# One-hot tiles by a spreading DMA and a compare on VectorE, in place of transposes on TensorE, in a graph attention kernel

## The chip, the cores and the metric

The kernel runs on one core of one Trainium2 chip. The time is that of the device, in microseconds (us), from one launch; the median of several runs is given. A profile is one execution recorded by the hardware profiler.

## What is computed

One layer of a graph transformer over 6250 nodes with 256 features. The input is normalized, then three parts follow: an attention over the edges of the graph, a linear attention over all nodes with a feed-forward part, and, after another normalization, a mixture of eight experts. The part that the change touches is the first. Cut to what matters:

```python
q = jnp.tanh(x @ Wq + bq)            # 25 features a node
k = x @ Wk + bk
w = jnp.sum(q[s] * k[d], axis=1) / d_k   # one score for each of 206250 edges
wmax = jax.ops.segment_max(w, d, num_segments=N)
ew = jnp.exp(w - wmax[d])
denom = jax.ops.segment_sum(ew, d, num_segments=N)
alpha = ew / denom[d]
out = jax.ops.segment_sum(alpha[:, None] * x[s], d, num_segments=N)
```

`s` and `d` are the source and the destination of each edge. The edges are sorted by destination.

## The kernel before, in words

**Blocks, chunks and groups.** The nodes are cut into 49 blocks of 128 (`NB`). The sorted edges are cut into tiles of 128, one edge per partition. A block of nodes takes the 36 tiles (`CH`) from the first one that holds an edge of it; where a block has more, a branch handles further chunks (`further_chunks`; it has no work for these inputs). The 36 tiles are worked on in 6 groups of 6 (`NG`, `GT`), and for the weights and the aggregation in 9 groups of 4 (`NP`, `PT`).

**The edge part of a block.** GpSimd gathers, with one indirect DMA per tile (L542), the row of the source node of each edge: features, a one, and q. For each tile VectorE makes a mask (`one_mask`, L1162) with edges on the partitions and the 128 nodes of the block along the columns: 0 where the edge's destination is that node, and minus 2 to the power of 100 elsewhere. The mask serves three ends. On VectorE it is added to the scores for the running maximum (L1186, L1188). On ScalarE the weights are its exponential with a bias per edge (L642). And TensorE needs it the other way round, with nodes on the partitions and edges along the columns, as a one-hot matrix: `turn_mask` transposes the six masks of a group on TensorE (L788) into PSUM, and `onehots` on ScalarE (L629) evacuates them, 128x768, as zeros and ones into `onehot`. With the one-hot tiles TensorE hands each edge the key of its destination (`keys`, L799, three bf16 parts of the key), VectorE multiplies it with the gathered q and adds up (L1176, L1179), and when the maximum of each node is known (L1198, `turn_max` L805, `shift` L1202 to L1210), TensorE hands each edge its node's maximum through the same one-hot tiles (`spread_max`, L810). VectorE turns that into the bias of the exponential (L1215, L1216). `aggregate` (L826) then adds the weighted rows up in PSUM.

**The dense part of a block.** Query features (L882, ScalarE L663 and L667, VectorE L1311), attention (L889, L1318 to L1328), its transposes (L868), the output product (L902), a first norm (`norm_1`, from L1332), transposes (L868), the feed-forward products (L913, L920), the second and third norm in one piece (`norm_2_3`, from L1345), transposes, the router (L930, L1355, L678, L1360 on) and the experts (L940, L686, L847, and L1274 for the sums). The last two of the four pairs of experts of a block are finished one step later (`late_parts`: `y2`, `y3` on TensorE, `s2`, `s3` on VectorE).

**The order of the work.** Each engine works its instructions off in order. The pipeline is written out by hand: in step s the aggregation of block s, the dense part of block s - 1, the late experts of block s - 2 and the edge part up to the bias of block s + 1 (its "front") are woven together. `ORDER` (L62) names the stages; each engine goes through the same list and runs those that it has a part in:

```python
ORDER = """xt t0 q qphi w0 y2 w1 e0 s2 att y3 w2 s3 a0 attT nb t1 k0 e1 w3 a1 o w4 t2 a2 w5 e2 a3 w6 a4 c x1T w7 t3
           e3 k1 f1a k2 f1b k3 f2a t4 f2b e4 a5 w8 a6 a7 a8 t5 e5 mg k4 xmT lg h0 rt h1 k5 h2 y0 cT mx h3 mt cb2 s0
           y1 s1 me""".split()
```

`t0` to `t5` are the transposes of the masks on TensorE, `e0` to `e5` the evacuations on ScalarE, `k0` to `k5` the key products on TensorE and the scores on VectorE, `w` the weights on ScalarE, `a` the aggregation, `me` the spread of the maximum on TensorE and the bias on VectorE. `f2b` on VectorE is the whole of `norm_2_3`. `AHEAD` and `FIRST` are the orders of the start, in which the keys and values of the linear attention are summed over all blocks besides (`kv_step`). The masks of VectorE stand in gaps of this order (`rest`, `ahead`, `nb`), made up to two blocks ahead.

**The queue of SP.** In each step SP waits for the bias of the front (`eb`) and loads the edges' sources and destinations for block s + 2 (L413, L414); stores the result of block s - 2 when its last expert sum is done (L478); loads keys (L450) and own rows (L456) for s + 2; and when the first expert sum (`s0`) of block s - 1 is done, loads three blocks of rows for the dense part (L459, L462, L463).

**Waits that matter here.** The attention's transposes wait for the attention and for the last sum of the late experts (`s3`, L896). `a0` waits for `s2`. `k1` to `k5` wait until the score bank has been read by L1176 of the group before. `onehot` exists once, so a new block's one-hot tiles can be made only after `spread_max` of the block before has read them.

Of the kernel before, what the change touches and what calls it, by code (L numbers as in the profile page):

```python
# [11 lines left out]
I32 = mybir.dt.int32  # L12
U32 = mybir.dt.uint32
ALU = mybir.AluOpType
# [3 lines left out]
P = 128  # L18
# [4 lines left out]
EDGES = 206250  # L23
# [19 lines left out]
XC = 7  # L43
# [9 lines left out]
STATS = [(0,), (1, 2), (3, 4), (5, 6)]  # L53
XW = NB // XC

# [56 lines left out]
def graph_block(nc, xpad, src_t, dst_t, dst_n, rowvec, kvvec, qkvec, colvec, wqk, wq, wkv, wo, w1, w2, rw, ew1, ew2, eb2, out):  # L112
    ctx = ExitStack()
    with ctx:
# [16 lines left out]
        knode = nc.dram_tensor("node_keys", (P, NB, 3 * SM), BF16).ap()  # L131
        tile_rng = nc.dram_tensor("tile_range", (2, NT), F32).ap()
# [12 lines left out]
        onehot = sb("onehot_t", [P, CH, P], BF16)  # L145
        wgt = sb("weights", [P, RING * PT, P])
# [51 lines left out]
        i_down, i_up = iotas[:, 0:NT], iotas[:, NT:2 * NT]  # L198

# [52 lines left out]
        s_fload, s_kvload, s_wload, s_xload, s_dn = sem("first_weights_loaded"), sem("kv_weights_loaded"), sem("weights_loaded"), [sem(f"x_loaded{i}") for i in range(XC)], sem("dst_tiles_loaded")  # L252
# [5 lines left out]
        s_more, s_sum, s_total = sem("further_counted"), sem("further_summed"), sem("further_total_ready")  # L258
        s_kvz, s_kvm = sem("kv_zeroed"), sem("kv_blocks_ready")

        s_rows, s_cols, s_hit = sem("row_ends_ready"), sem("range_cols_ready"), sem("tiles_compared")
        s_kvzero = sem("kv_bank_zeroed")
# [13 lines left out]
        def graph_signals(tag, places):  # L276
# [4 lines left out]
                "gat": {i: [sem(f"{tag}_rows_gathered{i}_{g}") for g in range(NG)] for i in places},  # L281
                "far": sig(f"{tag}_far_mask_ready", NG),
                "tr": sig(f"{tag}_mask_transposed", NG),
# [16 lines left out]
        M = graph_signals("m", (0, 1))  # L300
        V = graph_signals("v", (2,))
# [76 lines left out]
        def _(sp):  # L378
            sp.dma_start(dn[:, :, :], dst_n).then_inc(s_dn, 16)

            def load_x_part(i):
                sp.dma_start(nrow[:, i * XW:(i + 1) * XW, 0:D],
                             xpad[i * XW * P:(i + 1) * XW * P, :].rearrange("(b p) d -> p b d", p=P)).then_inc(s_xload[i], 16)

            for i in range(3):
                load_x_part(i)
# [3 lines left out]
            for i in range(3, XC):  # L390
                load_x_part(i)
# [17 lines left out]
            def load_edges(s, place, G, extra=0):  # L409
# [4 lines left out]
                sp.dma_start(dst_i[:, place, :], dst_t[:, bass.ds(tile, CH)]).then_inc(G["idx"][place], 16)  # L414

# [49 lines left out]
            def further(k, b, c):  # L465
                load_edges(b, 2, V, (c + 1) * CH)
                sp.dma_start(kcur[:, 0, :], knode[:, bass.ds(b, 1), :].rearrange("p b k -> p (b k)")).then_inc(V["key"][2], 16)
# [12 lines left out]
            def step(s, par):  # L480
                if s + 2 < NB:
                    load(s + 2, par)
# [17 lines left out]

            further_chunks(sp, further, lambda b: sp.nop(), keys_and_state)
            sp.wait_ge(f_ks, 16)
# [14 lines left out]
        def _(pool):  # L517
# [7 lines left out]
            nc.gpsimd.memset(nrow[:, :, C1:C1 + 1], 1.0).then_inc(s_rows, 1)  # L525
            nc.gpsimd.memset(nrow[:, :, CQ + SM:ROW], 0.0).then_inc(s_rows, 1)
# [43 lines left out]
        def _(act):  # L570
# [7 lines left out]
            act.wait_ge(s_rows, 2)  # L578

            def f_norm(j):  # L580
                blocks = PAIRS[j]
                act.wait_ge(f_rstd, 1 + next(i for i, g in enumerate(STATS) if blocks[-1] < (g[-1] + 1) * XW))
# [62 lines left out]

            def front_parts(f):
                return {f"e{g}": (lambda g=g: onehots(f, M, g)) for g in range(NG)}
# [54 lines left out]
            def further(k, b, c):  # L702
                for g in range(NG):
                    onehots(k, V, g)
# [790 lines left out]
```

## Time and profile before

| | us |
|---|---|
| median of 3 runs | 2642.49 (2639.51 to 2645.24) |
| the profiled execution, its own time | 2642.09 |
| its span, first to last instruction | 2640.3 |
| TensorE busy | 2538.4 (96%) |
| VectorE busy | 2096.9 (79%) |
| GpSimd busy | 1710.1 (65%) |
| ScalarE busy | 1449.0 (55%) |
| mean share of the 16 DMA engines, indirect gathers | 36.3% |

The mean granted TensorE clock is 0.994 of full speed. In the rows below, PE is TensorE's matmuls, DVE is VectorE, ACT ScalarE, POOL GpSimd, SP the engine that issues most DMAs, and SPq its queue. A number such as L788 is a line of the kernel. Busy time adds up the spans of an engine's instructions; it does not say what was waited for. The chain of waits goes back from the last instruction, at each step to what released it, so that its pieces fill the time without gaps. In a timeline the square brackets give how long the engine had been idle ahead of an instruction, and for whom.

### The profile page before, as it was taken

Reading aid. Unit: us, or ns where it says so; the run is one execution under the profiler, and the core shown is the slowest. Engines: PE = TensorE matmul, PEld = TensorE weight load, DVE = VectorE, ACT = ScalarE, POOL = GpSimd, SP = SyncE. Lnnn points to the kernel's source line nnn. Section 1 sums busy time; section 2 is a strip of 40 time slices with the busy share of each in tenths; the row PEclk is TensorE's granted clock in tenths of the full one; section 3 lists DMA queues with packets and bytes.
Section 4 is the critical chain, followed back from the end, with each engine's and each line's share of the span. In section 5 each row is a group of like instructions: output and inputs, shape, how many; then the busy total and the mean of one; then the engine's idle time right before and its main releaser. Section 6 shows DMA issues by size and latency. Waiting matters only on the chain.

```text
span 2640.3 us, 60229 instructions
## 1 busy us (share of the span) xinstructions
PE 2538.4 (96%) x21564; PEld 2232.1 (85%) x21565; DVE 2096.9 (79%) x8538; ACT 1449.0 (55%) x4100; POOL 1710.1 (65%) x1779
## 2 busy tenths in 40 slices
PE   6788999999999999999999999999999999999997
PEld 6555888888888888888888888888888888888886
DVE  6545788888888888888888888888888888888864
ACT  5344655655555556556565555565565565555653
POOL 0473577677776776776776777777777767777600
PEclk9999999999999999999999999999999999999998
DMA  9773344444444444444444444444444444444500
GB/s 264 251 226 105 99 123 129 122 123 129 120 124 128 120 125 126 122 129 122 124 128 120 124 129 118 125 127 121 126 125 125 128 120 124 131 117 125 123 9 5
DMA packets 170895, 333.84 MB, mean 126 GB/s; under 512 B 55896, under 2 KB 112608, under 8 KB 170080
## 3 DMA queue, kind: packets, MB, share of 16 engines
q0 software_dynamic: 84768, 256.61, 36.3%
q1 hardware_dynamic: 77856, 58.48, 7.4%
q10 hardware_dynamic: 7968, 14.83, 1.9%
q8 instruction: 174, 2.85, 0.4%
q14 instruction: 129, 1.06, 0.1%
HBM read 308.86 MB, written 20.93 MB: 125 GB/s over the span
## 4 chain that ended last, share of the span: by engine, by line
PE 90%; ACT 4%; DVE 3%; DMA 2%; issue 1%; SPq 0%; DVEq 0%; ACTq 0%
PE bank_agg L826 29%; PE bank_d L940 14%; PE bank_d L913 7%; PE bank_d L920 7%; PE bank_d L847 6%; PE bank_scores L799 4%; PE bank_t L788 4%; PE bank_agg L847 4%; PE bank_d L778 2%; PE bank_d L882 2%; PE bank_max L810 2%; PE bank_d L902 2%; ACT onehot_t L629 1%; PE bank_d L889 1%; PE bank_d L740 1%; DMA block_x<-xn_turned 1%
## 5 line engine op out<-in xcount | busy, mean ns | idle before, releaser
L542 POOL DMA_INDIRECT gathered_rows<-node_table,src_idx x1764 | 1704.4, 966 | 734.0 <-issue 553.4
L826 PE MATMUL bank_agg<-gathered_rows,weights 128*128 128x257 f32 x3528 | 806.6, 383 | 0.0
L826 PEld LDWEIGHTS bank_agg<-gathered_rows,weights 128*128 128x128 f32 x3528 | 664.3, 191 | 91.4 <-issue 2.4
L642 ACT ACTIVATE weights<-far_mask,exp_bias 128x128 f32<-128x128 bf16 x1764 | 554.4, 388 | 227.9 <-PE bank_agg L826 227.9
L1188 DVE SCALAR_TENSOR_TENSOR max_partial<-far_mask,scores,max_partial 128x128 f32<-128x128 bf16 x1470 | 409.5, 347 | 8.4
L629 ACT ACTIVATE onehot_t<-bank_t 128x768 bf16<-128x768 bf16 x294 | 234.9, 800 | 280.5 <-PE bank_t L788 280.5
L940 PE MATMUL bank_d<-xn_t,w_expert 128*128 128x128 f32 x3136 | 385.4, 279 | 0.0
L1162 DVE TENSOR_SCALAR far_mask<-iota_b,dst_local 128x128 bf16<-128x128 bf16 x1764 | 378.2, 266 | 5.5 <-DVE dst_local L1149 0.3
L940 PEld LDWEIGHTS bank_d<-xn_t,w_expert 128*128 128x128 f32 x3136 | 364.3, 193 | 6.6
L686 ACT ACTIVATE h_ff<-bank_d,col_vectors 128x128 f32<-128x128 f32 x588 | 162.9, 378 | 79.2 <-PE bank_d L940 78.6
L913 PE MATMUL bank_d<-xn_t,w_ff 128*128 128x128 f32 x1568 | 200.0, 281 | 0.9 <-ACT xn_t L657 0.9
L920 PE MATMUL bank_d<-w_ff,h_ff 128*128 128x256 f32 x784 | 191.4, 387 | 0.0
L847 PE MATMUL bank_d<-w_expert,h_ff 128*128 128x256 f32 x784 | 185.3, 379 | 0.0
L913 PEld LDWEIGHTS bank_d<-xn_t,w_ff 128*128 128x128 f32 x1568 | 183.8, 193 | 1.6 <-ACT xn_t L657 1.6
L799 PE MATMUL bank_scores<-block_keys,onehot_t 128*128 128x25 bf16 x5292 | 178.5, 174 | 0.0
L799 PEld LDWEIGHTS bank_scores<-block_keys,onehot_t 128*128 128x128 bf16 x5292 | 171.3, 96 | 8.1 <-issue 6.3
L788 PE MATMUL bank_t<-ident_b,far_mask 128*128 128x128 bf16 x1764 | 147.6, 220 | 20.9 <-DVE far_mask L1162 19.9
L788 PEld LDWEIGHTS bank_t<-ident_b,far_mask 128*128 128x128 bf16 x1764 | 119.6, 98 | 45.0 <-DVE far_mask L1162 23.4
L672 ACT ACTIVATE h_ff<-bank_d,col_vectors 128x128 f32<-128x128 f32 x392 | 112.0, 368 | 81.4 <-PE bank_d L913 81.4
L847 PEld LDWEIGHTS bank_d<-w_expert,h_ff 128*128 128x128 f32 x784 | 141.5, 190 | 15.2
L920 PEld LDWEIGHTS bank_d<-w_ff,h_ff 128*128 128x128 f32 x784 | 141.3, 190 | 15.3
L1264 DVE TENSOR_SCALAR ln_small<-ln_small 128x1 f32<-128x1 f32 x441 | 120.2, 273 | 11.0
(196 smaller groups left out, 3128.8 us busy)
## 6 DMA issues: line engine op xcount, KB each, us to landing
gathered_rows<-node_table,src_idx POOLq DMA_INDIRECT x1764, 3.1
own_rows<-node_table SPq DMA_DIRECT2D x49, 128.5 KB, 2.1
gathered_rows<-in_xpad SPq DMA_DIRECT2D x7, 896.0 KB, 10.8
block_x<-xn_turned SPq DMA_DIRECT2D x49, 128.0 KB, 2.9
xn_t_loaded<-xn_turned SPq DMA_DIRECT2D x49, 128.0 KB, 2.2
block_x<-in_xpad SPq DMA_DIRECT2D x49, 128.0 KB, 2.9
block_x<-node_table SPq DMA_DIRECT2D x49, 128.0 KB, 3.2
out<-result SPq DMA_DIRECT2D x49, 128.0 KB, 2.6
```

The costliest lines, as they stand in the source:

```text
L542: nc.gpsimd.indirect_dma_start(out=rows[:, par, j, :], out_offset=None, in_=table, in_offset=bass.IndirectOffsetOnAxis(ap=src_i[:, place, ...
L629: nc.scalar.activation(onehot[:, g * GT:(g + 1) * GT, :], b_t[g % 2][:, :, :], ACT.Identity, bias=1.0, scale=1.0 / BIG).then_inc(G["oh"][0 ...
L642: ins = nc.scalar.activation(wgt[:, j % (RING * PT), :], farm[:, par, j, :], ACT.Exp, bias=ebias[:, par, j:j + 1])
L788: ins = pe.transpose(b_t[g % 2][:, j, :], farm[:, par, g * GT + j, :], identb[:, :])
L799: ins = pe.matmul(b_s[:, j * SM:(j + 1) * SM], onehot[:, g * GT + j, :], kcur[:, par, a * SM:(a + 1) * SM], start=(a == 0), stop=(a == 2))
L826: ins = pe.matmul(b_a[:, 0:AGG], wgt[:, j % (RING * PT), :], rows[:, par, j, 0:AGG], start=(j == 0), stop=(j == CH - 1))
L847: ins = pe.matmul(b_y[p][:, e * D:(e + 1) * D], hex_[p][:, e, m, :], s_e2[:, 2 * p + e, m, :], start=(m == 0), stop=(m == 1))
L913: ins = pe.matmul(b_d[1 + half][:, m % 4 * P:(m % 4 + 1) * P], s_w1[:, c, m * P:(m + 1) * P], xt[:, c, :], start=(c == 0), stop=(c == 1))
L920: ins = pe.matmul(b_d[0][:, 0:D], hff[:, m, :], s_w2[:, m, :], start=(m == 0), stop=(m == FC - 1))
L940: ins = pe.matmul(b_d[1 + p % 2][:, (2 * e + m) * P:(2 * e + m + 1) * P], s_e1[:, 2 * p + e, c, m * P:(m + 1) * P], xt[:, c, :], start=(c ...
L1162: return v.tensor_scalar(farm[:, par, j, :], iota_b[:, :], dloc[:, j:j + 1], -BIG, ALU.not_equal, ALU.mult)
L1188: ins = v.scalar_tensor_tensor(mx[:, k, :], farm[:, par, j, :], score[:, j:j + 1], mx[:, k, :], ALU.add, ALU.max)
```

## The change

The destinations, padded, are stored once to DRAM as one row of int16 (`dst_row`): GpSimd narrows the int32 tile that the start loads anyway and stores it. In each step SP waits until `spread_max` of block s is done, reads the first tile of block s + 1 from the control row, and issues six DMAs; each brings the destinations of a group of six tiles (768 values) to all 128 partitions, into the bytes of `onehot` itself, seen as int16. VectorE compares each group in one operation with the node numbers of the block, one per partition (`node_id`), and writes bf16 ones and zeros over the same bytes. `turn_mask` on TensorE and `onehots` on ScalarE are gone. `ORDER` is not changed: VectorE now runs `e0` to `e5` at the places where ScalarE did, and `t0` to `t5` are empty. The mask itself is still made as before. Besides, the seven loads of x at the start are four, and a few semaphores are merged. In the branch of the further chunks the same is done with one semaphore for all groups.

```diff
+        dst_row = nc.dram_tensor("dst_row", (1, NT * P), I16).ap()
+        spread = onehot[:, :, :].rearrange("p a b -> p (a b)").bitcast(I16)
+        node_id = sb("node_id", [P, NB])
+        dst16 = farm[:, :, :, :].rearrange("p a b c -> p (a b c)").bitcast(I16)[:, 4 * NT:5 * NT]
...
+            def spread_dst(s, G, extra=0):
+                lo = sp.value_load(ctl[0:1, bass.ds(s, 1)], min_val=0, max_val=EDGES // P)
+                for g in range(NG):
+                    edge = nc.s_assert_within((lo + (extra + g * GT)) * P, 0, (NT - GT) * P, skip_runtime_bounds_check_because=(
+                        "a chunk starts at one of its block's tiles, before the padding"))
+                    sp.dma_start(spread[:, g * GT * P:(g + 1) * GT * P],
+                                 dst_row[0:1, bass.ds(edge, GT * P)].broadcast_to([P, GT * P])).then_inc(G["dst"][g], 16)
...
             def step(s, par):
+                if s + 1 < NB:
+
+                    sp.wait_ge(M["me"][0], at(M["me"], s))
+                    spread_dst(s + 1, M)
                 if s + 2 < NB:
                     load(s + 2, par)
...
+            sp.wait_ge(s_d16_w, 16)
             further_chunks(sp, further, lambda b: sp.nop(), keys_and_state)
+            spread_dst(0, M)
...
+            pool.wait_ge(s_dn, 16)
+            nc.gpsimd.tensor_copy(dst16, dn[:, :, :].rearrange("p a b -> p (a b)")).then_inc(s_d16, 1)
+            pool.wait_ge(s_d16, 1)
+            pool.dma_start(dst_row.rearrange("a (p c) -> (a p) c", p=P), dst16).then_inc(s_d16_w, 16)
...
-            def onehots(s, G, g):
-                act.wait_ge(G["tr"][0], at(G["tr"], s, g + 1))
-
-                nc.scalar.activation(onehot[:, g * GT:(g + 1) * GT, :], b_t[g % 2][:, :, :], ACT.Identity,
-                                     bias=1.0, scale=1.0 / BIG).then_inc(G["oh"][0], 1)
...
-            def turn_mask(s, par, G, g):
-                pe.wait_ge(G["far"][0], at(G["far"], s, g + 1))
-                if g >= 2:
-
-                    pe.wait_ge(G["oh"][0], at(G["oh"], s, g - 1))
-                for j in range(GT):
-                    ins = pe.transpose(b_t[g % 2][:, j, :], farm[:, par, g * GT + j, :], identb[:, :])
-                ins.then_inc(G["tr"][0], 1)
...
+            v.tensor_scalar(cols[:, 7:8], coli[:, 0:1], 1.0 / P, None, ALU.mult)
+            v.tensor_scalar(node_id[:, :], i_up[:, 0:NB], float(P), float(-P), ALU.mult, ALU.add)
+            v.tensor_scalar(node_id[:, :], node_id[:, :], cols[:, 7:8], 1.0, ALU.add, ALU.mult)
...
+                def compare(g):
+                    dve.wait_ge(G["dst"][g], s * G["dst_landed"] + G["dst_landed"])
+                    if G is V:
+                        fence(dve)
+                    v.tensor_scalar(onehot[:, g * GT:(g + 1) * GT, :].rearrange("p a b -> p (a b)"),
+                                    spread[:, g * GT * P:(g + 1) * GT * P], node, None, ALU.is_equal).then_inc(G["oh"][0], 1)
...
+                parts.update({f"e{g}": (lambda g=g: compare(g)) for g in range(NG)})
```

## Rows read from the trace of the kernel before

**Rows 1.** The page: busy time of the engines, and the transposes' group (xcount | busy us, mean ns | idle)

```profile
PE 2538.4 (96%) x21564; PEld 2232.1 (85%) x21565; DVE 2096.9 (79%) x8538; ACT 1449.0 (55%) x4100; POOL 1710.1 (65%) x1779
...
L788 PE MATMUL bank_t<-ident_b,far_mask 128*128 128x128 bf16 x1764 | 147.6, 220 | 20.9 <-DVE far_mask L1162 19.9
```

**Rows 2.** The chain of waits, 1300 to 1349 us: start us, us, what

```profile
1302.45 0.45 PE bank_scores L799 x18
...
1309.17 6.93 PE bank_agg L826 x32
1316.10 0.35 PE bank_t L788 x6
...
1317.62 0.61 PE bank_d L930 x4
...
1331.47 0.36 PE bank_t L788 x6
...
1338.76 0.22 PE bank_d L868 x2
...
1342.45 0.34 PE bank_t L788 x6
...
1348.04 0.22 PE bank_d L868 x2
```

**Rows 3.** Timeline of VectorE, 1300 to 1360 us: start us, us, line, [idle before <-releaser]

```profile
1300.60 0.31 DVE L1176 TENSOR_TENSOR score_products<-bank_scores,gathered_rows 128x150 f32<-128x150 f32 x1 [0.65 <-PE bank_scores L799]
...
1309.21 0.42 DVE L1345 TENSOR_TENSOR block_rows<-bank_d,block_rows 128x256 f32<-128x256 f32 x1 [1.58 <-PE bank_d L920]
...
1316.38 0.48 DVE L1229 SCALAR_TENSOR_TENSOR aggregate<-own_rows,softmax_cols,bank_agg 128x257 f32<-128x257 f32 x1
...
1319.20 0.16 DVE L1355 TENSOR_REDUCE router_small<-bank_d 128x1 f32<-128x8 f32 x1
...
1334.54 1.00 DVE L1274 SCALAR_TENSOR_TENSOR block_rows<-bank_agg,router,block_rows 128x256 f32<-128x256 f32 x2
...
1337.13 0.48 DVE L1274 SCALAR_TENSOR_TENSOR block_rows<-bank_d,router,block_rows 128x256 f32<-128x256 f32 x1 [0.30 <-PE bank_d L847]
...
1338.17 2.04 DVE L1162 TENSOR_SCALAR far_mask<-iota_b,dst_local 128x128 bf16<-128x128 bf16 x12
...
1342.49 0.42 DVE L1332 TENSOR_TENSOR block_rows<-bank_d,block_rows 128x256 f32<-128x256 f32 x1 [0.40 <-PE bank_d L902]
...
1346.11 0.48 DVE L1334 SCALAR_TENSOR_TENSOR block_rows<-block_rows,ln_small,row_vectors 128x256 f32<-128x256 f32 x1
...
1348.01 0.43 DVE L1341 TENSOR_TENSOR block_rows<-block_rows,row_vectors 128x256 f32<-128x256 f32 x1
```

**Rows 4.** Groups of VectorE by line and form: xcount | busy us, mean ns | idle

```profile
L1162 DVE TENSOR_SCALAR far_mask<-iota_b,dst_local 128x128 bf16<-128x128 bf16 x1764 | 378.2, 266 | 5.5 <-DVE dst_local L1149 0.3
...
L1186 DVE TENSOR_SCALAR max_partial<-far_mask,scores 128x128 f32<-128x128 bf16 x294 | 62.6, 283 | 1.7
...
L1030 DVE TENSOR_REDUCE gathered_rows<-onehot_t 128x13 f32<-128x1664 int32 x1 | 1.9, 1889 | 4.0 <-DMA onehot_t<-in_dst_n 4.0
```

**Rows 5.** Timeline of SP's queue, around 750 us and in the step of rows 3

```profile
749.35 0.33 SPq L459 DMA_DIRECT2D xn_t_loaded<-xn_turned  x1
...
750.20 0.43 SPq L463 DMA_DIRECT2D block_x<-node_table  x1
751.52 0.34 SPq L413 DMA_DIRECT2D src_idx<-in_src_t  x1
...
1330.93 0.33 SPq L459 DMA_DIRECT2D xn_t_loaded<-xn_turned  x1
```

**Rows 6.** DMA issues of the whole run: xcount, KB each, median us to landing

```profile
xn_t_loaded<-xn_turned SPq DMA_DIRECT2D x49, 128.0 KB, 2.2
...
block_x<-node_table SPq DMA_DIRECT2D x49, 128.0 KB, 3.2
```

**Rows 7.** Timeline of GpSimd: the first gather of a block

```profile
1342.37 0.94 POOL L542 DMA_INDIRECT gathered_rows<-node_table,src_idx  x1 [2.94 <-PE bank_agg L826]
```

More of the change, by code:

```diff
@@ L12 @@
 I32 = mybir.dt.int32
+I16 = mybir.dt.int16
 U32 = mybir.dt.uint32
@@ L42 @@
 D_CHAIN = 57
-XC = 7
 BIG = float(2.0 ** 100)
@@ L274, in graph_block, with grouped, graph_signals @@
         v_copy = sem("v_state_copied")
-        def graph_signals(tag, places):
+        def grouped(name, apart):
+            return [sem(f"{name}_{g}") for g in range(NG)] if apart else [sem(name)] * NG
+        def graph_signals(tag, places, apart):
             return {
@@ L389, in _ @@
             sp.dma_start(tile_rng[1].rearrange("(p c) -> p c", p=P), t_tmp[:, TPP:2 * TPP]).then_inc(s_rng_w, 16)
-            for i in range(3, XC):
+            for i in range(2, len(LOADS)):
                 load_x_part(i)
@@ L576, in _ @@
             load_weights(((s_wqk, wqk), (fq, qkvec.broadcast_to([P, 2 * SM])), (cv, colvec)), s_fload)
-            act.wait_ge(s_rows, 2)
+            act.wait_ge(s_pool, 7)
             def f_norm(j):
                 blocks = PAIRS[j]
-                act.wait_ge(f_rstd, 1 + next(i for i, g in enumerate(STATS) if blocks[-1] < (g[-1] + 1) * XW))
+                act.wait_ge(f_rstd, 1 + next(i for i, load in enumerate(LOADS) if blocks[-1] < load[1]))
                 for b in blocks:
@@ L709, in step @@
                 in_order(weight_parts(s, par, not dense), dense_parts(s - 1) if dense else {},
-                         front_parts(s + 1) if after else {}, {} if dense else kv_steps(kv_step), order=order)
+                         {} if dense else kv_steps(kv_step), order=order)
             further_chunks(act, further, lambda b: act.nop())
-            pipeline(lambda s, par, h: in_order(front_parts(s), kv_steps(kv_step), order=AHEAD), step,
+            pipeline(lambda s, par, h: in_order(kv_steps(kv_step), order=AHEAD), step,
                      lambda b, par, h: in_order(dense_parts(b)))
@@ L1004, in _, with statistics @@
             v.memset(ones[:, :], 1.0)
-            def statistics(group):
-                for i in group:
-                    dve.wait_ge(s_xload[i], 16)
-                    for b in range(i * XW, (i + 1) * XW):
-                        ins = v.bn_stats(st[:, b, :], nrow[:, b, 0:D])
+            def statistics(i):
+                lo, hi = LOADS[i]
+                dve.wait_ge(s_xload[i], 16)
+                for b in range(lo, hi):
+                    ins = v.bn_stats(st[:, b, :], nrow[:, b, 0:D])
                 link(ins)
-                b = slice(group[0] * XW, (group[-1] + 1) * XW)
+                b = slice(lo, hi)
                 mean, var, rstd, nmr, t1, t2 = [lnm[:, i, b] for i in range(6)]
@@ L1166, in finish, with graph_front @@
                     pass
-            def graph_front(s, par, place, h, G, start_cols, beside=None):
+            def graph_front(s, par, place, h, G, start_cols, node, beside=None):
                 tick, wait, link, close = chain_of(dve, G["chain"], s)
```

64 lines of the change are left out of this document (29 added, 35 removed).

## The prediction

> **What bounds the kernel now.** I read the page first: TensorE is busy for 96% of the span, VectorE for 79%, ScalarE for 55%, GpSimd for 65% [rows 1]. That is an average, so I then read the chain of waits over one step of the block pipeline [rows 2]. The reader should see that it is nearly all TensorE, piece behind piece. A step lasts 48.47 us: the same issue of SP falls at 749.35 and, twelve steps later, at 1330.93 [rows 5]. 47 of the 49 blocks run in this steady form (steps 1 to 47); the rest is start and end. Then I read VectorE's timeline of the same step, for the time that it waits before each piece [rows 3], because the change puts work there. Last came SP's queue and the time that its loads take to land [rows 5, 6], because VectorE will now wait for a load.
>
> The profiled execution took 2642.09 us with a span of 2640.3, the median of the runs is 2642.49: no correction is needed. A difference under about 0.2% (5 us) can't be told from none in this kernel.
>
> **What the change removes.** Per block, six groups of six transposes of the mask on TensorE (L788, 1764 in all [rows 1]). In the chain a group takes 0.34 to 0.36 us: 0.35 at 1316.10, 0.36 at 1331.47 [rows 2]. With the six groups that is 2 x 0.36 + 4 x 0.34, about 2.07 us a step, all on the path. ScalarE's six evacuations go too; ScalarE is at 55%, and every wait for it that the chain shows is for another piece, so I cost that at nothing. The waits of transposes for masks go as well, but they lie in the start.
>
> **What it adds on VectorE.** Six compares of 128x768, int16 in, bf16 out, with one scalar per partition. No such form is in the trace. The nearest row is the mask itself, bf16 to bf16 with such a scalar: 128 columns take 266 ns, and twelve in a row take 2.04 us, 170 ns each [rows 3, 4]. The same operation with float32 output takes 283 ns [rows 4]; a reduction, the slowest pace in the trace, takes 1.89 us for 1664 columns, 1.14 ns a column [rows 4]. At that pace the mask's 128 columns alone would be 146 of its 170 ns, with 24 left for all that an instruction costs besides, and float32 output would not make it slower. So I take the mask to run at about four times that pace: 36 ns of columns, some 135 to 230 fixed. Then 768 columns cost some 200 ns, VectorE is held 0.34 us, and the result is ready after 0.42. Bounds: half that pace adds 0.2 us to each, the reduction's pace 0.6; nothing cheaper than 0.25, the mask's own time, is to be had. The Trainium skill, "VectorE: DVE Perf Modes", section on the perf-mode tier table, gives a scalar operation on 2-byte data in SBUF four elements a cycle, which would hold for int16 too; the mask row agrees, the int16 form is in no row here.
>
> **What it adds on SP.** In each step six loads of 192 KB (128 rows of 1536 bytes, all from the same place in DRAM), 57.8 MB in all, issued after the spread of the maxima (L810) has ended, because they overwrite the one-hot tiles that it reads. I call that end M; it is 1331.47 [rows 2]. SP is busy there: it issues three block loads from M - 0.54 on (1330.93), the last ends 1.28 us after the first began, and the next issue comes at most 0.89 us later, the register load included [rows 5]. So the first new load goes out at about M + 1.6. The three ahead of it: the first lands 2.2 us after its issue, the third, issued 0.85 us later, 3.2 us after [rows 5, 6]. From the first landing to the third are 1.85 us, 0.93 each. If the new load lands 0.93 behind the third, that is M - 0.54 + 0.85 + 3.2 + 0.93 = M + 4.44. Bounds: as if alone, M + 1.6 + 2.2 = M + 3.8 or somewhat less; for 1.5 times the bytes, M + 4.9. I take 4.44, since there is a queue ahead of it in every step. The Trainium skill, "DMA: Bandwidth & Descriptors", section on the anatomy of one DMA, has 2.0 us plus bytes over 436 GB/s for a DMA of the GpSimd path, here 2.45 us and a landing at about M + 4.1 as an estimate; by it the sum below would be 0.0 a step. Behind SP's new wait and its six issues (0.33 to 0.43 us each by the rows) stand the index loads, the output store and the key load. The index loads go out some 3 us later; GpSimd first needs them at 1342.37, M + 10.9 [rows 7]; the store waits for the late expert sums anyway. The other five groups, at 0.93 each, land by M + 9.1, and the second compare comes at 12: hidden.
>
> **Where VectorE's new work meets the path.** I follow one step, times from M.
> - *First compare.* TensorE starts the q product at M, 0.36 earlier than now. VectorE ends the q feature at 1334.54 - 1331.47 - 0.36 = 2.71 [rows 3] and then must wait for the load: 4.44, compare to 4.8. What is queued behind it is the late expert sums and the attention. They take until the masks at 1338.17, less the 0.30 us wait for TensorE: 3.33 [rows 3], so to 8.15. TensorE's transposes of the attention (L868) need both; without the wait they would start at 1338.76 - 1331.47 - 0.36 = 6.93 [rows 2]. **Stall A: 1.22 us.**
> - *Second to fourth compare.* From the masks to the first norm (L1332) VectorE needs 3.92 (1338.17 to 1342.49 less 0.40 of waiting) [rows 3] and 0.34 for the compare: 12.4. The norm's first result comes 4.10 later, 16.5; TensorE wants it at 8.15 + 9.28 - 0.68 = 16.75 [rows 2]: no stall. VectorE is through at 12.4 + 5.95 = 18.35 [rows 3], two compares to 19.03, product of the scores to 19.34. TensorE wants the bank at 16.75 + 2.54 = 19.29 (1302.45 + 48.47 - 1348.04, less a group) [rows 2]. **Stall B: 0.05.**
> - *Fifth compare.* It stands behind the long norm chain. TensorE ends its ff2 product at 19.34 + 6.38 = 25.72 (1302.45 to 1309.17, less one group) [rows 2]; VectorE comes out of its three groups of scores at 19.03 + 7.03 = 26.06 (1300.60 to 1309.21, less 1.58) and needs 7.17 for the norms (1309.21 to 1316.38) [rows 3]: 33.23, compare ready at 33.65. TensorE has only the aggregation to cover it, 6.93 us [rows 2], and reaches the key product at 32.65. Today that product needs no VectorE there. **Stall C: 1.0.**
> - *Sixth compare.* VectorE reaches the router maximum (L1355) 2.82 us after the last compare [rows 3], 1.26 after TensorE's logits against 0.96 now (1317.62 + 0.61 to 1319.20) [rows 2, 3]. ScalarE's gelu waits behind it. I take **0.1** (0 to 0.3).
>
> **The sum.** -2.07 + 1.22 + 0.05 + 1.0 + 0.1 = +0.30 us a step, times 47 = +14 us. Outside of these 47 steps: the first two blocks' transposes go, but their 2.4 MB come while the DMA engines are busy, GpSimd narrows the destinations and stores them once, VectorE has three small operations more, and seven loads of x become four of the same bytes. No row prices these together; I put 0, with 8 us either way. 2642.1 + 14 = **2656 us**.
>
> **The rivals.**
> 1. *The load lands early enough* (M + 3.7): stall A shrinks by 0.74, the sum is -0.44 a step, 2642 - 21 = 2621 us. For it: a lone load lands in 2.2 us. Against: three loads are always just ahead of it. Between this and the forecast lies a landing near M + 4.1, with no difference that can be told. Chance 0.30 for faster, 0.12 for no difference.
> 2. *VectorE compares at half the pace or less*: int16 may not get the pace of bf16. All six compares lie on the path, so 0.2 us each is 1.2 a step, 2656 + 56 = 2712; at the reduction's pace 0.6 each, 3.6 a step, 2825 us. It decides from 0.1 us per compare on. Chance 0.10.
> 3. *GpSimd becomes the bound.* Its 36 gathers a step leave it 2.94 us of waiting for TensorE [rows 7]. With the six compares holding it up for all of their 2.5 us it just fits; if each gather also took 0.08 us longer beside the new loads it would not: 0.1 us more per gather is 3.6 a step, 0.7 over what is free, 2690 us. The Trainium skill, "SBUF — State Buffer", section on who interferes with whom, says that VectorE's two-port modes lock GpSimd out of a shared port pair; no run here shows it for this form yet. Chance 0.05.
> 4. *VectorE is not in the way at all* (the waits overlap): the full 2.07, 97 us, 2545 us. The norm chain is longer than its cover, so 0.03, counted as faster.
>
> The forecast with its own spread (landing between M + 4.2 and M + 4.9, 2645 to 2680) has 0.40, of it nearly all slower. Together: faster 0.33, same 0.12, slower 0.55. The range of eight in ten takes in rival 1 and half pace: 2618 to 2715.
>
> **What would show it.** In the profile after: no L788; six compares a step of about 0.4 us (0.6 or 1.0: rival 2); before the first of them a wait of VectorE for the DMA of 1.5 to 2 us; TensorE waiting about 1.2 us ahead of the attention transposes and about 1 us at the fifth key product, for the compare; and the step at about 48.8 us. The forecast is wrong if VectorE's wait at the first compare is under 1 us, if the key product doesn't wait, or if GpSimd no longer waits for TensorE.

## The result, and the profile of the changed kernel

The changed kernel takes 2799.35 us (median of 4 runs, 2790.05 to 2806.6), the kernel before in the same comparison 2642.86. The ratio is 1.0591, with a 95% interval of 1.0558 to 1.0625: slower by 5.9%, where the forecast was 2656 us with a range up to 2715. The profiled execution is the slowest of the four, 7 us above their median; it has a span of 2804.8 us and a mean granted clock of 0.963, against 0.994.

The page of the changed kernel: busy time of the engines, the group of the compares, and the new loads with their median time to landing.

```profile
PE 2543.6 (91%) x19800; PEld 2195.8 (78%) x19801; DVE 2189.7 (78%) x8835; ACT 1242.0 (44%) x3806; POOL 1711.4 (61%) x1781
...
L1208 DVE TENSOR_SCALAR onehot_t<-onehot_t,node_id 128x768 bf16<-128x768 int16 x294 | 117.7, 428 | 176.7 <-DMA onehot_t<-dst_row 176.7
...
onehot_t<-dst_row SPq DMA_DIRECT2D x294, 192.0 KB, 5.2
```

The reader should see two things beside [rows 1]. TensorE has 1764 instructions fewer and yet is busy for as long as before, so the rest takes longer somewhere. And a compare takes 428 ns in the mean, as forecast, while VectorE stands still for 176.7 us ahead of 48 of them, for the loads.

The waits of the changed kernel, all steps: who waited for whom, us in total, times, longest. "Issue" in the first line means that the profile names no releaser.

```profile
PE bank_agg L834 <- issue: 119.2, 46, 4.3
PE bank_scores L808 <- DVE onehot_t L1208: 36.0, 47, 0.8
DVE onehot_t L1208 <- DMA onehot_t<-dst_row: 176.7, 48, 8.0
```

Now one step, in which the maxima are spread by 1402.24 (this is M). SP's queue, start and duration:

```profile
1401.70 0.33 SPq L476 DMA_DIRECT2D xn_t_loaded<-xn_turned  x1
1402.07 0.43 SPq L479 DMA_DIRECT2D block_x<-in_xpad  x1
1402.55 0.43 SPq L480 DMA_DIRECT2D block_x<-node_table  x1
1403.74 2.97 SPq L430 DMA_DIRECT2D onehot_t<-dst_row  x6
1407.47 0.33 SPq L422 DMA_DIRECT2D src_idx<-in_src_t  x1
```

VectorE's timeline in the same step, with the idle time ahead of an instruction in brackets:

```profile
1404.38 0.61 DVE L1327 SCALAR_TENSOR_TENSOR q_min<-bank_d,bq_plus,q_min 128x128 f32<-128x128 f32 x2 [1.22 <-ACT q_min L687]
...
1408.27 0.42 DVE L1208 TENSOR_SCALAR onehot_t<-onehot_t,node_id 128x768 bf16<-128x768 int16 x1 [3.28 <-DMA onehot_t<-dst_row]
1408.60 1.00 DVE L1290 SCALAR_TENSOR_TENSOR block_rows<-bank_agg,router,block_rows 128x256 f32<-128x256 f32 x2
```

The three block loads go out, then the first new load at M + 1.50, as forecast (M + 1.6). VectorE has ended the q feature at M + 2.75 (forecast 2.71). Then it stands still until M + 6.03, when the first compare can start. Over 45 of the steps the median of that start is M + 6.38, and the wait ahead of it is 3.6 us in the mean; forecast were M + 4.44 and 1.73.

The chain of waits in that step: start, duration, what.

```profile
1405.76 1.73 PE bank_d L855 x8
1407.49 2.21 issue
1409.70 2.80 PE bank_agg L834 x8
1412.51 0.43 PE bank_d L876 x2
...
1413.41 2.24 PE bank_agg L834 x8
...
1438.02 0.43 DVE onehot_t L1208
...
1438.50 0.62 PE bank_scores L808 x18
```

TensorE ends the late experts at 1407.49 and stands still for 2.21 us. In the kernel `a0` waits for the expert sum `s2`, which stands behind the compare on VectorE; in the trace that sum (L1290 above) ends at 1409.60, and `a0` starts at 1409.70. Then eight matmuls of the aggregation take 2.80 us, and eight more 2.24. In the kernel before such eights take 1.73 to 1.83 in the chain. Stretches of the same step, with the busy time of PE, PEld, DVE, ACT and POOL, the granted clock, the DMA engines' share and GB/s:

```profile
1405.70:1407.50 1.80, 1.79 (x9) 1.23 (x7) 0.00 (x0) 1.80 (x7) 1.50 (x2) 1.00 0.73 183
1407.50:1409.70 2.20, 0.00 (x0) 0.03 (x1) 1.36 (x4) 0.44 (x2) 1.59 (x3) 1.00 1.00 335
1409.70:1412.50 2.80, 2.80 (x9) 2.22 (x10) 2.66 (x11) 0.00 (x0) 0.50 (x1) 0.68 0.90 328
1412.50:1416.50 4.00, 4.00 (x34) 3.55 (x33) 3.51 (x18) 2.35 (x8) 0.07 (x1) 0.80 0.16 43
1416.50:1436.00 19.50, 19.47 (x154) 17.59 (x153) 17.91 (x74) 8.13 (x27) 14.93 (x16) 1.00 0.39 105
```

The granted clock is full (2.4 GHz) during the standstill, lies for part of the next 7 us at its lower level of 1.2 GHz (the means of 0.68 and 0.80 mix the two), and is full again behind that. So TensorE pays for the standstill twice: while it waits, and then in slower work (e7 tests this). The second stop is seen further down the chain: the key product waits for the fifth compare, which ends at 1438.45.

**The step added up.** Between the third and the last issue of `xn_t_loaded` lie 46 steps. For every kernel below the table divides the length of that stretch, TensorE's busy time and what is left of it by 46.

| | time, us | step, us | busy, us | idle, us | clock |
|---|---|---|---|---|---|
| before | 2642.9 | 48.47 | 47.91 | 0.55 | 1.00 |
| after | 2799.4 | 52.16 | 48.12 | 4.04 | 0.97 |
| e1 no loads | 2607.2 | 47.80 | 46.42 | 1.39 | 0.99 |
| e2 first compare late | 2609.0 | 47.86 | 46.45 | 1.41 | 0.99 |
| e3 fifth compare early | 2726.5 | 50.36 | 47.16 | 3.20 | 0.98 |
| e4 both | 2586.4 | 47.34 | 46.23 | 1.11 | 1.00 |
| e5 first load alone | 2762.2 | 51.12 | 47.64 | 3.48 | 0.98 |
| e6 other rows as source | 2764.1 | 51.19 | 47.70 | 3.49 | 0.98 |
| e7 filler in the gap | 2766.2 | 51.10 | 48.58 | 2.52 | 0.99 |
| e8 first load in free bytes, fifth early | 2564.8 | 46.94 | 46.08 | 0.86 | 1.00 |
| e9 block loads behind | 2689.8 | 49.51 | 47.32 | 2.18 | 0.98 |
| e10 the same, first load alone | 2686.0 | 49.30 | 47.12 | 2.17 | 0.99 |
| e11 first load in free bytes | 2605.7 | 47.79 | 46.35 | 1.44 | 1.00 |
| e12 block loads behind, fifth early | 2635.9 | 48.38 | 46.54 | 1.84 | 1.00 |

The changed step is 3.69 us longer, 170 us over 46 steps. The start is 4.5 us shorter (the third issue falls at 308.61 against 313.06). In the 3.69 us, idle time has grown by 3.49 and busy time by 0.21, although the transposes are gone. By the lowest row that takes 1.83 us off the busy time (47.91 to 46.08), so some 2.0 us of a step (48.12 against 46.08) are work that takes longer than there.

### The profile page after: what moved, and what is told of

Same layout as the page of the kernel before. It is cut to its first block, busy times and chain, and to the rows that moved or that the text cites. A ratio compares the mean times of both kernels' runs of the same rounds, so it can differ in the third digit from the quotient of the medians.

```text
span 2804.8 us, 57535 instructions
## 1 busy us (share of the span) xinstructions
PE 2543.6 (91%) x19800; PEld 2195.8 (78%) x19801; DVE 2189.7 (78%) x8835; ACT 1242.0 (44%) x3806; POOL 1711.4 (61%) x1781
## 4 chain that ended last, share of the span: by engine, by line
PE 67%; DVE 19%; DMA 5%; issue 5%; ACT 2%; SPq 2%; DVEq 0%
PE bank_agg L834 16%; PE bank_d L948 14%; PE bank_d L921 7%; PE bank_d L928 6%; PE bank_scores L808 5%; PE bank_d L855 4%; DMA onehot_t<-dst_row 4%; DVE ln_small L1280 3%; PE bank_d L796 2%; DVE block_rows L1290 2%; PE bank_agg L855 2%; DVE ln_small L1281 2%; PE bank_d L876 2%; PE bank_d L910 2%; DVE ln_small L1269 2%
## 5 line engine op out<-in xcount | busy, mean ns | idle before, releaser
L834 PE MATMUL bank_agg<-gathered_rows,weights 128*128 128x257 f32 x3528 | 838.3, 393 | 121.3 <-issue 119.2
L834 PEld LDWEIGHTS bank_agg<-gathered_rows,weights 128*128 128x128 f32 x3528 | 681.6, 196 | 236.1 <-issue 138.7
L948 PE MATMUL bank_d<-xn_t,w_expert 128*128 128x128 f32 x3136 | 427.0, 298 | 0.0
L948 PEld LDWEIGHTS bank_d<-xn_t,w_expert 128*128 128x128 f32 x3136 | 406.7, 212 | 6.4
L677 ACT ACTIVATE xn_t<-bank_d 128x256 f32<-128x256 f32 x147 | 56.4, 383 | 561.5 <-PE bank_d L876 561.5
L1208 DVE TENSOR_SCALAR onehot_t<-onehot_t,node_id 128x768 bf16<-128x768 int16 x294 | 117.7, 428 | 176.7 <-DMA onehot_t<-dst_row 176.7
L808 PEld LDWEIGHTS bank_scores<-block_keys,onehot_t 128*128 128x128 bf16 x5292 | 174.7, 97 | 65.6 <-DVE onehot_t L1208 54.9
L706 ACT ACTIVATE h_ff<-bank_d,col_vectors 128x128 f32<-128x128 f32 x588 | 165.4, 371 | 115.0 <-PE bank_d L948 114.6
L808 PE MATMUL bank_scores<-block_keys,onehot_t 128*128 128x25 bf16 x5292 | 179.3, 174 | 36.0 <-DVE onehot_t L1208 36.0
L928 PE MATMUL bank_d<-w_ff,h_ff 128*128 128x256 f32 x784 | 181.1, 384 | 0.0
L796 PE MATMUL bank_d<-block_rows,block_x 128*128 128x512 f32 x196 | 97.9, 625 | 19.6 <-DMA block_x<-xn_turned 19.6
```

The lines of the kernel that those rows point to most:

```text
L706: ins = nc.scalar.activation(hex_[p][:, e, m, :], b_d[1 + p % 2][:, (2 * e + m) * P:(2 * e + m + 1) * P], ACT.Gelu, bias=cv[:, c:c + 1])
L808: ins = pe.matmul(b_s[:, j * SM:(j + 1) * SM], onehot[:, g * GT + j, :], kcur[:, par, a * SM:(a + 1) * SM], start=(a == 0), stop=(a == 2))
L834: ins = pe.matmul(b_a[:, 0:AGG], wgt[:, j % (RING * PT), :], rows[:, par, j, 0:AGG], start=(j == 0), stop=(j == CH - 1))
L928: ins = pe.matmul(b_d[0][:, 0:D], hff[:, m, :], s_w2[:, m, :], start=(m == 0), stop=(m == FC - 1))
L948: ins = pe.matmul(b_d[1 + p % 2][:, (2 * e + m) * P:(2 * e + m + 1) * P], s_e1[:, 2 * p + e, c, m * P:(m + 1) * P], xt[:, c, :], start=(c ...
```

## The experiments

The theory after the result: the first new load comes late, and its standstill costs TensorE the wait and the clock; the fifth compare costs 0.8 us more. Rivals: the load is only the sign of another delay; the clock falls for another reason; the load is slow by itself (one source row, 128 destinations), by the five behind it, or by the three ahead of it.

**e1, no loads in the steps.** The compares use what the bytes hold, so the one-hot tiles are not those of the block, and nothing is loaded or waited for.

```diff
-                    spread_dst(s + 1, M)
-                    dve.wait_ge(G["dst"][g], s * G["dst_landed"] + G["dst_landed"])
+                    dve.wait_ge(G["dst"][g], (s if G is V else 0) * G["dst_landed"] + G["dst_landed"])
```

> The six loads of each step are left out (only the first block's are made), and the compares don't wait; the one-hot tiles are then wrong, the work of the engines is the same. Theory (the load): the late landing of the first group stops VectorE for 3.8 us a step, TensorE stands still for 2.9 us behind it, and its granted clock then falls to half for some us, 1.8 us more. Without loads a step falls from 52.2 us to 52.2 - 2.9 - 1.8 = 47.5, the run to about 2595 us (2580 to 2615), and the mean clock is back at 0.99. Rival (the compare work itself is what VectorE has no room for): at least 2750 us. Rival (the loads slow the gathers): GpSimd's gathers land sooner and the wait of TensorE ahead of the aggregation shrinks only by part, 2650 to 2750 us.

Measured: 2607.19 us, ratio 0.9865 [0.9849, 0.9882]. The six compares by themselves leave a gain of 36 us. The 192 us to the changed kernel come through the loads, by their traffic or by the wait for them.

**e2, the first compare behind the late experts.** Same loads, same arithmetic. The diff shows the piece of `ORDER` that changes, here and below.

```diff
-w1 e0 s2 att y3 w2 s3 a0
+w1 s2 att y3 w2 s3 e0 a0
```

> Only the place of the first compare in VectorE's order is changed: behind the late expert sums and the attention, in place of ahead of them. The load lands at M + 6.0 (M: end of the spread of the maxima), and VectorE reaches the new place at M + 6.0 too; the key product needs it at M + 7.2. Theory (the load's wait blocks what is queued behind it): stall and half clock go, about 2600 us (2585 to 2640), the stall at the fifth compare stays at 0.8 us a step. Rival (DMA traffic or the compares themselves cost): no more than a third of the 156 us comes back, above 2740 us.

Measured: 2609.02 us, 0.9871 [0.9854, 0.9887], within 2 us of the kernel without loads. So the loads cost nothing that can be told by their traffic: what costs is that VectorE's queue stands behind the first one. The stop at the fifth compare is still there:

```profile
PE bank_scores L808 <- DVE onehot_t L1208: 38.7, 50, 1.0
```

**e3, the fourth and fifth compare ahead of the norm chain.**

```diff
-f2b e4 a5 w8 a6 a7 a8 t5 e5 mg
+e4 e5 f2b a5 w8 a6 a7 a8 t5 mg
```

> Only the fifth and sixth compare are moved, ahead of the long norm chain on VectorE, where it waited 1.6 us in the kernel before. Theory: the wait of TensorE for the fifth compare (36 us in all, 0.77 a step) goes, and with it some of the longer pieces behind it: 2799 - 40 = about 2760 us (2745 to 2775). Rival (the norm chain starts later by the two compares and TensorE waits for it at the next transposes instead): 2790 to 2800 us.

Measured: 2726.49 us, 1.0329 [1.0308, 1.0349]. Both ranges were missed, the theory's and the rival's. The wait of L808 is gone, but the gain is 73 us and not 40: idle falls by 0.84 us a step, near the 0.77 expected, and busy time by 0.96 too. The second standstill also costs clock: the expert products behind it (L948) are at full pace in every step here, although the first standstill is still there (table at e7).

**e4, both.**

```diff
-w1 e0 s2 att y3 w2 s3 a0
+w1 s2 att y3 w2 s3 e0 a0
...
-f2b e4 a5 w8 a6 a7 a8 t5 e5 mg
+e4 e5 f2b a5 w8 a6 a7 a8 t5 mg
```

> Both moves together. Theory (two stalls that add, a clock loss that follows the first): a step of 48.47 - 2.07 + 0.1 = 46.5 us, 46 of them, and 5 us less at the start: about 2547 us (2535 to 2575), a mean clock of 0.99. Rival (the two gains are not additive, VectorE is the bound behind them): 2600 us or more.

Measured: 2586.39 us, 0.9786 [0.9769, 0.9802], 11 us above the range that was expected. Two reasons are in the table and the waits: TensorE's busy time falls by 1.7 us a step here (47.91 to 46.23) and not by 2.07, and ScalarE's gelu (L706), behind a router that starts later, is waited for:

```profile
PE bank_d L948 <- ACT h_ff L706: 18.7, 47, 0.4
```

**e5 and e6: why is the load late?** In e5, SP issues groups 2 to 6 only when the first has landed. In e6 the loads take 128 different rows of a weight tensor in place of one row 128 times; the one-hot tiles are then not those of the block.

```diff
                 for g in range(NG):
+                    if g == 1 and G is M:
+                        sp.wait_ge(G["dst"][0], s * G["dst_landed"] + G["dst_landed"])
```

```diff
+                    if G is M:
+                        source = w1.rearrange("p a b -> p (a b)").bitcast(I16)[:, g % 5 * GT * P:(g % 5 + 1) * GT * P]
```

> The changed kernel, but SP issues the loads of groups two to six only when the first has landed. Theory A (the first load is late because the five behind it share the 16 DMA engines with it): it lands some 3 us after its issue in place of 4.5, the wait of VectorE falls from 3.8 to about 2.3 us a step, and the run to 2700 to 2750 us. Theory B (this load is slow by itself, or what is ahead of it makes it late): the wait stays at 3.5 to 3.8 us and the run at 2790 to 2810.

> The loads take 1536 bytes from 128 different rows of a weight in DRAM in place of one row for all partitions; the one-hot tiles are then wrong, bytes and work are the same. Theory C (all 16 engines read the same 1.5 KB, and DRAM serves that slowly): the first load lands 1.5 us earlier, and the run falls below 2750 us. Otherwise (the bytes and the queue count, not the place): 2785 to 2815 us, a landing within 0.3 us of the changed kernel's 5.2 us median.

Measured: 2762.15 us, 1.046 [1.0435, 1.0485], and 2764.05 us, 1.0463 [1.0445, 1.048]. Both fall between their theories. The wait for the first load is 146.3 and 147.6 us in place of 176.7, so each takes some 0.6 us off the 3.6 a step; neither explains most of it.

**e7, filler.** Thirty transposes of the identity into an unused bank on TensorE, between `y3` and `a0`: work without use, in the place of the standstill.

```diff
+            def filler():
+                for _ in range(5):
+                    for j in range(GT):
+                        pe.transpose(b_t[0][:, j, :], identb[:, :], identb[:, :])
```

> The changed kernel with 30 useless transposes a step more on TensorE, where it stands still ahead of the aggregation (1.7 us of work in a gap of 2.2 to 2.9). Theory (the half clock follows from the standstill): with the gap filled the granted clock stays at 1.0, the pieces behind it are short again, 1.5 us a step, and the run is faster with more work: 2710 to 2750 us. Rival (the long pieces have another cause, such as the loads' traffic): 2795 to 2830 us.

Measured: 2766.24 us, 1.0475 [1.0457, 1.0493], 16 us above the expected range, but 33 us below the changed kernel with more work in it. VectorE waits for the load as before (180.5 us). What changed are the eights behind the gap. Here is the one behind it in the chain of one step:

```profile
1445.70 1.83 PE bank_agg L834 x8
```

Of the 94 eights of L834 past the start, 33 were over 20% longer than the shortest in the changed kernel, and none here. The loads are the same in both, so the slow stretch follows the standstill and not the traffic. The expectation was missed because a second place had been overlooked: the 32 expert matmuls (L948) behind the fifth compare, the transposes and the logits. In the kernel before they take 3.67 us each time. In the changed kernel they took up to 5.30 us, and were slow in 26 of 46 steps (mean 4.59); here (L953) in 9 of 46 (mean 3.99).

The two places can be told apart by the busy time of these two lines, in us, over the same 46 steps (they have other line numbers in some of the kernels):

| | aggregation, L834 | experts, L948 |
|---|---|---|
| before | 754.1 | 359.7 |
| after | 785.1 | 401.1 |
| e3 fifth compare early | 784.6 | 359.7 |
| e7 filler in the gap | 754.9 | 374.2 |
| e9 block loads behind | 755.0 | 397.8 |
| e11 first load in free bytes | 751.5 | 368.3 |
| e12 block loads behind, fifth early | 754.9 | 359.7 |

Each stop is followed by slow work in its own place: e3 takes away the second stop and only the experts recover, e9 shortens the first and only the aggregation does.

**e8, the first load in free bytes.** It is issued some 3.4 us ahead of M, into bytes of the partial maxima (`max_partial`) that are free once the greatest have been taken, and the fifth compare is early as in e3.

```diff
+                    sp.wait_ge(M["mx"][0], at(M["mx"], s + 1))
+                    spread_dst(s + 2, M, groups=range(1), first=spread0)
```

> The first group's destinations are loaded into the bytes of the running maximum, which are free 4 us before the spread of the maxima ends, and the load is issued then; the first compare keeps its place, the fifth and sixth stand ahead of the norm chain. Theory (only the late landing made the first compare dear): VectorE waits under 0.3 us for it, no half clock, a step of 47.0 to 47.4 us, 2570 to 2595 us, as with the late place. Rival (VectorE, 0.34 us later at the attention, holds TensorE up all the same): above 2605 us.

Measured: 2564.81 us, 0.9711 [0.9695, 0.9727]: 2.9% faster than before, the best version, and 5 us under the expected range. SP's queue shows the first load 5 us ahead of the other five; no wait of VectorE for a load is left in the steps:

```profile
1428.46 0.34 SPq L431 DMA_DIRECT2D max_partial<-dst_row  x1
1431.40 0.33 SPq L477 DMA_DIRECT2D xn_t_loaded<-xn_turned  x1
...
1433.46 2.79 SPq L431 DMA_DIRECT2D onehot_t<-dst_row  x5
```

**e9 to e11: what is ahead of the load.** In e9 the three block loads, 384 KB, are issued behind the six new ones. They are wanted a whole step later. e10 is e9 with the wait of e5. e11 is e8 with the order of the changed kernel.

```diff
                     spread_dst(s + 1, M)
+                if 2 <= s < NB:
+
+                    sp.wait_ge(d_eu[0], at(d_eu, s - 2, 1))
+                    load_xt(s, par)
+                    load_x(s, par)
...
-                if 1 <= s < NB - 1:
-
-                    sp.wait_ge(d_eu[0], at(d_eu, s - 1, 1))
-                    load_xt(s + 1, 1 - par)
-                    load_x(s + 1, 1 - par)
```

> The three block loads (rows of the next block and its transposed rows), which SyncE issues just ahead of the first destination load, are issued behind all six instead; they are wanted a whole step later, so nothing should wait for them. This starts the first load some 0.7 us sooner (SyncE is busy with them for 0.7 us past the end of the maxima), and takes 384 KB from in front of it. Theory A (the bytes queued in front explain what is still open of the late landing): the wait for the first load falls from 176.7 us by 0.7 us and 0.6 to 1.0 us more a step, to some 95 to 115 us in all, landing median at or under 4.5 us, and the time to 2700 to 2735 us. Theory B (they do not matter, the load is slow by itself and by the five behind it): only the 0.7 us go, wait 140 to 150 us, landing median stays at 5.2, time 2755 to 2775 us.

> As the run before, and SyncE issues the second destination load only once the first has landed. Nothing of SyncE's own is in flight beside the first load, only GpSimd's gathers. Theory A (sharing in front and behind is the cause): the first load lands within 3 to 3.6 us of its issue, the wait for it falls to 60 to 85 us, time 2665 to 2710 us. Theory B (the broadcast from one row is slow by itself): landing stays at 4.3 us as in the run with the first load alone, wait 110 to 120 us, time 2720 to 2750 us.

> The first load of a chunk goes a little ahead of the end of the maxima into bytes that are free then, as in the best version so far, but the order of VectorE's work is that of the changed kernel (fifth compare in its late place). Theory (the two standstills add up): the stop at the first compare is gone, the one at the fifth stays at some 38 us in all, so the time is that of the best version plus the 22.6 us that lay between the two runs with the first group late: 2587 us (2578 to 2600). Rival (once the first standstill is gone, the clock holds, and the second costs only itself or is taken up elsewhere): 2565 to 2577 us.

Measured: e9 2689.78 us, 1.0174 [1.0152, 1.0196]: 110 us gained by moving three issues, 10 us more than theory A's range allowed. e10 2685.97 us, 1.0162 [1.0143, 1.0181]: with the block loads gone from the front, the five behind hardly matter (4 us). e11 2605.74 us, 0.9865 [0.9848, 0.9881], as e1 and e2, and 19 us above the theory's likeliest value: with the fifth compare late, 41 us are lost against e8. It has the order of e1 with the loads in place, so it says once more that their traffic costs nothing that can be told (1.5 us). SP's queue and VectorE in e9, in a step with M at 1402.46:

```profile
1403.52 3.91 SPq L430 DMA_DIRECT2D onehot_t<-dst_row  x6
1407.47 0.43 SPq L476 DMA_DIRECT2D xn_t_loaded<-xn_turned  x1
```

```profile
1407.44 0.42 DVE L1208 TENSOR_SCALAR onehot_t<-onehot_t,node_id 128x768 bf16<-128x768 int16 x1 [2.24 <-DMA onehot_t<-dst_row]
```

The waits of e9:

```profile
DVE onehot_t L1208 <- DMA onehot_t<-dst_row: 86.2, 48, 7.8
PE bank_scores L808 <- DVE onehot_t L1208: 37.2, 47, 1.0
PE bank_agg L834 <- issue: 28.0, 43, 2.1
```

VectorE's wait is halved. The table follows it in the median of the steps, in us; "from issue" runs from the issue of the first load to the first compare:

| | load issued | first compare | from issue | VectorE's wait, mean |
|---|---|---|---|---|
| after | M + 1.51 | M + 6.38 | 4.74 | 3.60 |
| e5 first load alone | M + 1.50 | M + 5.72 | 4.09 | 2.98 |
| e6 other rows | M + 1.35 | M + 5.69 | 4.27 | 3.02 |
| e9 block loads behind | M + 0.75 | M + 4.38 | 3.63 | 1.66 |
| e10 the same, first load alone | M + 0.75 | M + 4.24 | 3.49 | 1.59 |

What the three block loads cost is 2.0 us: 0.76 because SP is busy with them past M, 1.1 because the load takes longer behind them (0.6 of it with the five others held back, 4.09 to 3.49). The aggregation behind the first gap runs at full pace in all steps of e9 (1.83 us each time), but the experts still fall to the lower clock, in 24 of 46 steps. Two stretches of such a step, columns as above:

```profile
1436.50:1438.50 2.00, 1.48 (x25) 1.24 (x26) 1.93 (x7) 0.38 (x1) 1.39 (x3) 1.00 0.40 112
1438.50:1443.80 5.30, 5.30 (x39) 5.29 (x39) 4.70 (x32) 2.78 (x7) 4.08 (x5) 0.68 0.52 144
```

**e12, e9 and the fifth compare early.** Only the order of issues and compares differs from the changed kernel; no free bytes are needed.

> The block loads behind the six destination loads, as two runs ago, and the fourth and fifth compare ahead of the norm chain, as in the version with the fifth early. Needs no free bytes, only order. Theory (the two remedies add up, each with its part of the clock): 2690 us less the 41 us that the fifth compare was worth with the first load out of the way, and less up to 73 us, its worth in the changed kernel itself: 2617 to 2649 us, likeliest 2632 us, granted clock at or above 0.98 in the steps, the wait for the first load unchanged at some 86 us. Rival (once one standstill is shorter, the clock falls no longer for the other, so that nothing but its own 0.8 us a step is gained): 2650 to 2655 us.

Measured: 2635.92 us, 0.9981 [0.997, 0.9992], 4 us from the likeliest value: 163 us less than the changed kernel, and 8 us less than the kernel before, which is little more than break-even. The clock is 1.00 over the steps; 1.84 us of idle time a step remain: some 0.6 ahead of `a0` (27.7 us in all), 0.5 at the logits as in the kernel before (23.2), 0.4 for the gelu, as in e4 (18.5), and 0.2 at the attention's transposes (10.0).

## Why the prediction was wrong

Right were the side (slower), that VectorE's wait for the first load and the fifth compare would both stop TensorE, the second of these places, and most terms.

- *Removed.* 2.07 us a step was forecast for the transposes. TensorE's busy time falls by 1.83 where the clock is full (e8), less in the others. The forecast was 0.2 too large.
- *The compare.* 0.42 us ready, 0.34 held; measured 0.42 in the rows and 428 ns in the mean. Rival 2 is refuted by that. Rival 3 is refuted too: the gathers take 966 ns as before and stand 1.25 us apart, and GpSimd still waits for TensorE:

```profile
1416.43 0.94 POOL L571 DMA_INDIRECT gathered_rows<-node_table,src_idx  x1 [6.23 <-PE bank_agg L834]
```

- *Stall C,* at the fifth compare: 1.0 forecast, 0.77 measured (36.0 us over 47). Stall B: none. The sixth compare is not a wait by itself.
- *Start.* 0 with 8 either way; it is 4.5 us shorter.
- **The step that failed first is the landing of the first load.** The prediction put it at M + 4.44: "If the new load lands 0.93 behind the third". The issue at M + 1.5 held, and so did the third block load's own time (3.3 us to landing in the changed kernel's page, so some M + 3.6). The new one then came not 0.93 but some 2.8 us behind it, in the median of the steps: 4.74 us from its issue. Of these, the block loads ahead account for 1.1 (e9), the five loads behind for 0.65 (e5), and the one source row for some 0.5 (e6); these parts overlap and do not add up. The lower bound, "as if alone", was mis-sized too: it took 2.2 us from a block load, and with nothing of SP's queue beside it the new load takes 3.49 (e10). [Rows 5, 6] were of loads of 128 KB; the new six bring 1.15 MB at once, and the DMA engines' share is 0.73, 1.00 and 0.90 in the first three stretches above. With the block loads out of the way the first compare starts at M + 4.38, 0.06 from the forecast, so 4.44 is about right for a load with no block loads ahead of it, while the prediction had reckoned with three. The Trainium skill, "DMA: Bandwidth & Descriptors", section on the anatomy of one DMA, has a fit for DMAs of the GpSimd path that gives 2.45 us for 192 KB as an estimate; for these loads of SP the rows disagree with it, since the quickest row is the 3.49 of e10.
- *Stall A.* It was forecast as 1.22 us ahead of the attention's transposes. Those wait only 4.6 us in all 46 steps. The stop is one piece earlier, at `a0`, which waits for `s2`; the prediction followed the transposes alone. It is 2.59 us a step there (119.2 us over 46). The place alone would not have changed the sum much: in e9, where the landing is as forecast, TensorE waits 0.6 us at `a0` and 0.2 at the transposes, less than 1.22. The late landing is what made it large.
- **The term that was left out is TensorE's clock.** In the kernel before, idle time was 0.55 us a step and the clock full in every step, so no row priced a longer stop. Each of the two standstills is followed in part of the steps by a stretch at 1.2 GHz. Against e12, whose clock is full in every step, the aggregation is busy for 30.2 us more (785.1 to 754.9) and the experts for 41.4 (401.1 to 359.7). Together that is 1.6 us a step, 72 us in all, half of the miss of 143 us. The other 0.5 us or so of longer work is not the clock: e12 has as much at full clock (busy 46.54 against 46.08 in e8). The Trainium skill, "TensorE: Matmul & The Clock Gate", section on the HAM clock gate, has it that the clock is dropped when the engine idles and comes back with work; the rows agree in that both slow stretches come behind an idle one.
- *Rival 1* (a landing at M + 3.7, 2621 us) was not tried as such. e11 goes further, since no wait for the load is left, and takes 2605.7. *Rival 4*, a full gain of 97 us, is closest to e8, with 78.

By terms, from the forecast's +0.30 us a step: waiting at stall A +1.47 (2.69 at `a0` and the transposes, against 1.22), clock +1.56, other longer work +0.48, transposes +0.24, stall C -0.23, the small stalls -0.12. That makes +3.70; 3.69 was measured.

What stays open: why the load takes 3.5 us from its issue even with nothing of SP's queue about it, where 128 KB in rows of their own took 2.2 in the kernel before. The single source row has a part of some 0.5 us by e6 (4.74 to 4.27), in the crowded case; GpSimd's gathers, which run beside it in every version, were not taken away. What makes up the 0.5 us of longer work at full clock was not tested. Nor is it shown what decides in which of the steps the clock falls behind the second stop: it did in 26 of 46, and in 6 of 46 in e11, with nearly the same wait there.

## What to carry to other kernels

When a tile is reused in place, the load into it starts only at its last reader, so its full latency, and all that SP has queued or in flight at that moment, can land on the engine that needs it first: look at what is issued just ahead, and move what is not wanted soon behind it (110 us here, for three issues). Put the first use behind other work of that engine, or give the first piece bytes of its own (190 us and more). And price a standstill of TensorE at its length plus the slower stretch behind it; removing work from TensorE pays only as long as no gap opens in its place.

## What was not expected of the hardware

- A gap of 2.2 us in TensorE's work was followed by two stretches, 7 us together, with mean granted clocks of 0.68 and 0.80. Useless transposes in the gap made the kernel 33 us faster.
- 1.15 MB of loads in a step, at a DMA share of 1.0 and 335 GB/s in the stretch in which the first land, did not slow the kernel once nothing waited for them (e2 against e1: 1.8 us). GpSimd's gather instructions took 966 ns as before. Whether their data lands later is not shown: the median is 3.7 us against 3.1, but the trace has it for only 294 and 150 of the 1764.
- A queue in front costs more than the queue behind: 384 KB ahead of the load made it 1.1 us longer with the five loads behind and 0.6 without; 960 KB behind it 0.65 us with the block loads in front, and 0.14 without.
